# Pairwise products of fields: the loads that later pairs need are issued in two bursts between the stores

## What was changed

Each load now carries the pair that first needs it. Those needed before pair 60 (x5, w0, x4, x3, w1, x2) are issued first. Behind store 20 come x1 and w2, behind store 38 come x0, w3 and w4, on the same queue as the stores. Nothing else is changed.

```diff
--- before.py
+++ after.py
@@ -24,6 +24,7 @@
 STORE = 2
 STAGE_RING = 4
 DMA_SCRATCH = 1024
+BURSTS = ((20, 60), (38, 95))
 
 FIELD_ORDERS = ((0, 1, 2, 3), (2, 0, 3, 1))
 
@@ -50,11 +51,11 @@
         for b in range(min(i, j) // BLOCK, fields // BLOCK):
             if b not in seen:
                 seen.add(b)
-                order.append(("x", b))
+                order.append((p, "x", b))
         if k < len(loads) and p == loads[k][0]:
-            order.append(("w", k))
+            order.append((p, "w", k))
             k += 1
-    order += [("x", b) for b in range(fields // BLOCK) if b not in seen]
+    assert len(seen) == fields // BLOCK
     return order
 
 
@@ -71,6 +72,10 @@
     loads = weight_loads(n_pairs)
     load_of = [k for k, (a, b) in enumerate(loads) for _ in range(a, b)]
     order = load_order(pairs, fields, loads)
+    ends = [due for _, due in BURSTS] + [n_pairs]
+    first_loads = [load for load in order if load[0] < ends[0]]
+    late_loads = {after: [load for load in order if due <= load[0] < end]
+                  for (after, due), end in zip(BURSTS, ends[1:])}
 
     lefts, first_pair, end_pair = [], [], []
     for p, (i, _) in enumerate(pairs):
@@ -113,8 +118,7 @@
 
         @block.sync
         def _(sp):
-
-            for what, n in order:
+            def load(what, n):
                 if what == "x":
                     sp.dma_start(x_sb[:, n * BLOCK:(n + 1) * BLOCK, :],
                                  x[n].rearrange("e (f n) -> e f n", f=BLOCK)).then_inc(x_loaded[n], 16)
@@ -123,10 +127,15 @@
                     sp.dma_start(w_sb[:, a * emb:b * emb],
                                  w[a * emb * emb:b * emb * emb].rearrange("(e n) -> e n", e=emb)
                                  ).then_inc(w_loaded[n], 16)
+
+            for _, what, n in first_loads:
+                load(what, n)
             for g in range(n_stores):
 
                 sp.wait_ge(multiplied, (g + 1) * STORE)
                 sp.dma_start(out[g], stage[:, g % STAGE_RING, :]).then_inc(stored[g % STAGE_RING], 16)
+                for _, what, n in late_loads.get(g, ()):
+                    load(what, n)
 
             for r in range(STAGE_RING):
                 sp.wait_ge(stored[r], 16 * len(range(r, n_stores, STAGE_RING)))
```

## The program it belongs to

```python
# x (4096, 24, 128), W (276, 128, 128), all float32
pairs = np.array(list(itertools.combinations(range(F), 2)), dtype=np.int32)
pi, pj = (pairs[:, 0], pairs[:, 1])
xi = x[:, pi, :]
xj = x[:, pj, :]
p = jnp.einsum('bpe,pef->bpf', xi, W) * xj
```

## The kernel as it stood

| | |
|---|---|
| time, median of 3 runs | 284.11 us (284.01 to 284.58) |
| the profiled execution's own time | 284.58 us |
| its span, slowest core (all: 275.9 to 283.0) | 283.0 us |
| busy: TensorE, VectorE, GpSimd, ScalarE | 217.1, 168.1, 76.6, 40.3 us |
| moved by DMA | 94.16 MB, mean 333 GB/s |
| HBM read, written | 21.63 MB, 72.35 MB |
| chain that ended last, by engine | PE 67%, DMA 26% |
| store, issue to landing, median | 7.3 us |

### Its profile

How to read it: one execution, slowest core, us unless ns; L and a number is a source line. 1 busy time by engine, 2 the same in 40 slices (tenths; PEclk the granted TensorE clock), 3 DMA queues, 4 the chain that set the end, 5 groups by cost and what they waited for, 6 DMA issues and landing times.

```text
span 283.0 us, 2820 instructions; the slowest of 8 cores (275.9 to 283.0 us)
## 1 busy us (share of the span) xinstructions
PE 217.1 (77%) x816; PEld 173.3 (61%) x816; DVE 168.1 (59%) x138; ACT 40.3 (14%) x81; POOL 76.6 (27%) x84
## 2 busy tenths in 40 slices
PE   0047960000499999999999999999999999999950
PEld 0014740000378887888887888888878888888830
DVE  0005700000577787787877777777767777898860
ACT  0044120000012121121121112111211122111000
POOL 0017860000025252252252226222622226232100
PEclk9999995555588888888888888888888888899996
DMA  6999999999999999999998788788877888799994
GB/s 164 324 320 324 354 289 359 331 354 365 374 345 349 347 352 340 351 357 350 352 349 343 324 344 344 298 353 330 351 305 315 340 345 330 321 390 343 352 352 178
DMA packets 11534, 94.16 MB, mean 333 GB/s; under 512 B 1280, under 2 KB 1280, under 8 KB 1408
## 3 DMA queue, kind: packets, MB, share of 16 engines
q1 hardware_dynamic: 11520, 93.98, 90.7%
HBM read 21.63 MB, written 72.35 MB: 332 GB/s over the span
## 4 chain that ended last, share of the span: by engine, by line
PE 67%; DMA 26%; DVE 1%; issue 1%; POOL 1%; DVEq 1%; ACT 1%; SPq 0%; ACTq 0%; POOLq 0%
PE products L209 64%; DMA out<-stage 20%; DMA w_sb<-w 6%; PE products L191 3%; DVE stage L227 1%; POOL left_lo L165 1%; DVEq L89 1%; ACT left_hi L141 0%; ACT w_hi L150 0%; SPq L119 0%; DVEq L225 0%; ACT L150 0%; DVEq L221 0%; SPq L128 0%; ACTq L145 0%
## 5 line engine op out<-in xcount | busy, mean ns | idle before, releaser
L227 DVE TENSOR_TENSOR stage<-products,x_sb 128x1024 f32<-128x1024 f32 x138 | 168.1, 1224 | 106.6 <-DMA out<-stage 43.6
L209 PE MATMUL products<-left_hi,w_lo 128*128 128x512 f32 x264 | 92.2, 433 | 37.2 <-DVE stage L227 34.9
L172 POOL TENSOR_TENSOR w_lo<-w_sb,w_hi 128x256 fp32r<-128x256 f32 x69 | 50.6, 736 | 179.9 <-ACT w_hi L150 179.9
L209 PE MATMUL products<-left_lo,w_hi 128*128 128x512 f32 x264 | 90.0, 425 | 0.0
L209 PE MATMUL products<-left_hi,w_hi 128*128 128x512 f32 x264 | 89.7, 424 | 0.0
L209 PEld LDWEIGHTS products<-left_hi,w_lo 128*128 128x128 f32 x264 | 55.8, 212 | 53.0 <-issue 42.1
L209 PEld LDWEIGHTS products<-left_lo,w_hi 128*128 128x128 f32 x264 | 56.1, 213 | 11.6
L209 PEld LDWEIGHTS products<-left_hi,w_hi 128*128 128x128 f32 x264 | 56.1, 212 | 11.6
L150 ACT ACTIVATE w_hi<-w_sb 128x256 fp32r<-128x256 f32 x69 | 28.6, 417 | 197.8 <-PE products L209 190.3
L191 PE MATMUL products<-x_sb,w_sb 128*128 128x512 f32 x24 | 14.2, 725 | 18.2 <-DMA w_sb<-w 18.2
L165 POOL TENSOR_TENSOR left_lo<-x_sb,left_hi 128x1024 fp32r<-128x1024 f32 x11 | 26.2, 2386 | 6.0 <-ACT left_hi L141 6.0
## 6 DMA issues: line engine op xcount, KB each, us to landing
out<-stage SPq DMA_DIRECT2D x69, 1024.0 KB, 7.3
x_sb<-x SPq DMA_DIRECT2D x6, 2048.0 KB, 34.1
w_sb<-w SPq DMA_DIRECT2D x4, 2048.0 KB, 42.9
w_sb<-w SPq DMA_DIRECT2D x1, 640.0 KB, 58.0
```

What stands on the lines that cost most here:

```text
L172: nc.gpsimd.tensor_tensor(w_lo[:, k % SPLIT_RING, :], w_sb[:, at], w_hi[:, k % SPLIT_RING, :].bitcast(F32), AluOpType.subtract).then_inc(w ...
L209: done = nc.tensor.matmul(products[:, p % product_ring, cut], stationary, moving[:, s % LEFT_RING, cut], start=m == 0, stop=m == len(passe ...
L227: nc.vector.tensor_tensor(stage[:, g % STAGE_RING, at], products[:, p % product_ring, :], x_sb[:, j, :], AluOpType.mult).then_inc(multipli ...
```

## Measured

The kernel needs nearly the same time, 0.48% more.

| | before | changed |
|---|---|---|
| time, median of 5 runs each | 284.58 us (284.01 to 284.91) | 285.78 us (285.63 to 286.25) |
| ratio | | 1.0048, 95% interval 1.0028 to 1.0068 |
| span of the slowest core, its mean over 8 cores | 283.0, 280.9 us | 284.2, 281.3 us |
| DMA queue q1, share of 16 engines | 90.7% | 96.0% |

A forecast was written before the change was run, and what follows sets the result against it. It took the front loads, then TensorE's pace, as the bound, passing to the DMA queue after the change: 46.1 us to the first store, 226.8 us of transfers, 2.3 us behind, 1.1 us outside the span, 276.3 us; range 268 to 282.5.

The forecast's parts named there:

- the front: Start of the kernel: five of eleven loads, 9.04 MB or 27.1 us at 334 GB/s, leave; store 0 lands near 46.1 us.
- the path goes over to the queue: At the bursts (12 and 14 us at 350 GB/s): stores held back, ring of four fills, TensorE waits, DMA engines stay full.
- The sum by TensorE: Whole kernel by TensorE's pace: 261.55 less 27 us, some 8 us per burst, 21.4 us tail, 1.1 us more: 273 us.
- 80.3 MB at 354 GB/s, 226.8 us: After store 0 lands at 46.1 us: 68 stores (71.3 MB) and 9.04 MB of loads take 226.8 us at 354 GB/s.
- 2.3 us behind the last transfer: End of the kernel: 2.3 us added after the last transfer, taken from the profile of the kernel before.
- the size of the gain: Whole kernel: only the queue's slack from 150 to 250 us is gained, with 276 us forecast.
- nothing for the turn: Where loads follow stores: no extra cost in the sum, one rate of 354 GB/s for remaining loads and stores together.
- The other side: After store 0: a queue mixing reads with stores moves only 334 GB/s, 240.4 us, ending at 290 us; slower given 0.09.

## Looking back

### Why the prediction was wrong

The prediction said faster, 276 us (268 to 282.5), with 0.87 for faster; measured were 285.78 us against 284.58, slower by 0.5% (ratio 1.0028 to 1.0068).

- **Main cause.** The transfers need nearly the whole time in both orders, so the 27.7 us by which TensorE resumes earlier buy no bandwidth; only what TensorE's pace leaves unused in the queue could be won, and the two bursts of loads among the stores cost more than that. With TensorE's products cut from three to one, the kernel took 280.73 us with all loads in front and 284.79 us with the two bursts. So the slack was worth 3.6 us (284.36 less 280.73), the bursts took 4.1 us, and by subtraction some 0.8 us more come from TensorE, whose whole work made the changed kernel 1.20 us slower than the kernel before where a third of it made it 0.43 us slower. What the bursts cost lies in their first 8 us each, in which the DMA engines are fully busy and move 231 and 250 GB/s instead of 350; why they are slow there stays open.
- **Right: the front.** It said that five loads (9.04 MB) less in front let the first store land near 46.1 us. It landed at 45.5 us instead of 73.2, and TensorE resumed at 47.1.
- **Right: the path goes over to the queue.** It said that each burst would hold back stores until the four buffers that wait to be stored are full and TensorE waits, with the DMA engines full. The queue's share of the DMA engines' time rose from 90.7% to 96.0%, and the chain that ended last has two stores of 24.4 and 24.5 us from issue to landing. The sum by TensorE, 273 us with some 8 us of wait at each burst, had its wait too short (the longest was 11.8 us); with that for both bursts it gives some 281 us, still under the measured time. Without the late loads, and with a third of TensorE's work, the kernel took 254.75 us: the time goes with the bytes.
- **Wrong: the term "80.3 MB at 354 GB/s, 226.8 us", for what remains behind the first store's landing.** From there to the end of the span it took 238.7 us (284.2 less 45.5), 336 GB/s on average. Stores between the bursts ran at 347 to 350, not 354, which is 2.6 us at 350; the 8 us at the head of each burst ran at 231 and 250 GB/s, which at 350 is 8 x 119/350 + 8 x 100/350 = 5.0 us lost; and the last 9 us ran at 220 GB/s, 3.3 us lost, because behind the last VectorE operation nothing new fills the queue. Another 1 us or so went where stores ran at 345 to 347 GB/s. The tail was in the kernel before too (198 GB/s in its last 8 us), and the sum should have taken it from there. Its 2.3 us behind the last transfer were something else, the end of VectorE's chain: in both kernels the last packet ends 0.9 us before the span does. And the timed execution of the profile exceeds its span by 1.6 us in both kernels, not 1.1. So 0.6 us less in front, 11.9 more for this term, 2.3 less behind it and 0.5 more outside the span make the 9.5 us between 276.3 and 285.78.
- **Wrong: the size of the gain, against its own reason.** It said that only the slack from 150 to 250 us is gained. The kernel before moved 330 and 335 GB/s there, so at 350 that slack is 100 x 17.5/350 = 5.0 us, while the sum took 8 us off (284.1 to 276.3). With TensorE's work cut to a third and the loads in front it was 3.6 us.
- **Wrong: nothing for the turn, as one rate for loads and stores was taken from stretches that hold only one of them.** No stretch of the kernel before shows loads coming in among running stores; its one turn goes the other way, from loads to stores, and cost nothing (the stretch of the kernel before from 66 to 78 us, which holds it, moved 376 GB/s). The same 9.04 MB of loads cost 26.3 us in front and 30.4 us in two bursts.
- **The other side.** It gave 290 us if loads among stores moved only 334 GB/s. The average of 336 GB/s came close to that number, but not by this mechanism: between the bursts stores alone kept 347 to 350 GB/s. With the loads on a second queue, stretches in which both kinds ran side by side did move 334 and 337 GB/s on one core, no less than loads alone, and what was slow was the first 8 us of each burst (222 and 244 GB/s).
- **Not the main cause: TensorE's waits and clock.** TensorE stood still behind each burst, and the granted clock then fell to 0.50, the lower of its two levels (1.2 GHz). One burst of 9.04 MB gave the longest wait of TensorE, 26.2 us, and 283.65 us, while five short bursts gave 288.52 us. With one, two and five such places where loads follow on stores the kernel stood 0.7 us under, 1.2 and 4.2 us over the one before.

The Trainium skill, HBM Reference, section Specifications (TRN2), states some 358 GB/s for each core of a pair. By that figure 94.16 MB take 263 us, an estimate from that page. The trace agrees for a queue full of stores, which moved 350 GB/s. It differs where loads end and stores follow: the kernel before moved 376 GB/s from 66 to 78 us, so the figure is no ceiling for a stretch of some us. The Trainium skill, DMA: Bandwidth & Descriptors, section Issuing engines are not separate DMA queues, says that transfers started by different engines end up on the same 16 DMA engines. The run with the bursts on ScalarE's queue agrees: the two queues took 84.8% and 10.1% of the same 16 engines' time, and the second queue won nothing (287.10 us).

### What to carry to other kernels

When the DMA engines are busy over 90% of the span, first take the time that the same transfers need in the same order with most of the compute cut away (here 280.7 of 284.4 us): that difference is about what an earlier start of the compute can win, however much earlier it is. Then count the turns from stores to loads, 1 to 2 us each here, and put late loads into as few bursts as the buffers bear, not as many small ones. A rate for a mixed queue is not to be taken from stretches that hold one kind only.

### What the runs showed of the hardware

- When all eight cores bring loads in among running stores, the chip's total falls from about 2800 to about 1900 GB/s for some 8 us; the stores slow down first, with packets of 596 ns instead of 377, before load packets have begun in number. It is so on one queue and on two.
- A core's stores can slow down before it has issued a load of its own: with the bursts on ScalarE's queue one core fell from 332 to 232 GB/s at 152 us and issued its loads at 155.74 us.
- Loads alone ran at 334 GB/s on one core in front (33 to 66 us of the kernel before) and at about 2500 GB/s over eight cores in the first burst; stores alone at 350 and at about 2800. The way back, from loads to stores, costs nothing: 3475 GB/s over 4 us behind the first burst, and 376 GB/s on one core of the kernel before over the 12 us that hold it.
- What makes the turn slow stays open. That all cores share it, and turn at nearly the same moment, may be part of it; a kernel in which only some cores turn, or each at another time, wasn't tried.
